# Two products without use behind the scores of five head pairs in the second attention

### Which function is being tuned?

```python
q = _split_heads(x @ Wq.T + bq)          # 16 heads of 16
k = _split_heads(x @ Wk.T + bk)
v = _split_heads(x @ Wv.T + bv)
scores = jnp.einsum('bhqd,bhkd->bhqk', q, k) / scale
scores = jax.nn.sigmoid(scores - mu) * jnp.exp(scores)
scores = scores / jnp.sum(scores, axis=-1, keepdims=True)
out = jnp.einsum('bhqk,bhkd->bhqd', scores, v)
return out.transpose(0, 2, 1, 3).reshape(b, s, h * hd) @ Wo.T + bo
```

### What does the change do?

Behind the scores of pairs 1 to 5 in the second pass, TensorE makes two more products: a 128 x 128 bf16 identity times 512 columns of bf16 weights, into the first bank of the area in which the weighed values are gathered later. Nothing waits for them and nothing reads what they leave; the first weighing of values starts that bank anew.

```diff
+                def idle_product():
+
+                    pe.matmul(pv_out[:, 0:2, :], identb[:], fqT[:], start=True, stop=True)
...
                             scores(b, u, p, S["s2_mm"])
+                            if 1 <= p <= 5:
+                                idle_product()
+                                idle_product()
                             if p == 6:
                                 weigh_values(b, u, 0)
```

### Where does the old version spend its time?

How to read it: one execution, slowest core, us unless ns; L and a number is a source line. 1 busy time by engine, 2 the same in 40 slices (tenths; PEclk the granted TensorE clock), 3 DMA queues, 4 the chain that set the end, 5 groups by cost and what they waited for, 6 DMA issues and landing times. The chain is left out here.

```text
span 824.0 us, 15994 instructions
## 1 busy us (share of the span) xinstructions
PE 723.3 (88%) x5608; PEld 574.6 (70%) x5608; DVE 450.3 (55%) x1136; ACT 349.0 (42%) x596; POOL 121.6 (15%) x166
## 2 busy tenths in 40 slices
PE   5687899999889999999999999996788998887546
PEld 4566677677767999999999999984455665564212
DVE  4455767767764442353222332233787778865677
ACT  2232453244324212221112222317588978898213
POOL 2010112221222030000001001003323321111000
PEclk8789999999998999999999999999789988989855
DMA  5969675376358466555555655646367534660002
GB/s 162 190 111 246 64 84 80 57 102 83 64 72 272 172 227 238 180 166 189 186 185 196 191 178 198 176 108 97 58 82 103 88 66 54 77 77 1 1 13 89
DMA packets 70710, 102.66 MB, mean 125 GB/s; under 512 B 8160, under 2 KB 58472, under 8 KB 70512
## 3 DMA queue, kind: packets, MB, share of 16 engines
q1 hardware_dynamic: 67504, 93.34, 50.9%
q0 software_dynamic: 3136, 8.40, 3.5%
HBM read 63.88 MB, written 12.58 MB: 93 GB/s over the span
## 5 line engine op out<-in xcount | busy, mean ns | idle before, releaser
L1841 PEld LDWEIGHTS psum<-arena 128*128 128x128 f32 x1248 | 144.9, 192 | 1.9
L1841 PE MATMUL psum<-arena 128*128 128x128 f32 x1248 | 146.1, 275 | 0.0
L1892 PE MATMUL psum<-arena 128*128 x624 | 141.3, 379 | 0.8 <-DVE arena L1390 0.8
L846 ACT ACTIVATE arena<-psum,arena 128x128 f32<-128x128 f32 x156 | 44.5, 368 | 194.5 <-PE psum L1841 114.9
L1892 PEld LDWEIGHTS psum<-arena 128*128 128x128 f32 x624 | 115.5, 190 | 15.3 <-issue 1.2
L1803 PE MATMUL psum<-arena 96*128 96x256 bf16 x512 | 84.3, 299 | 26.4 <-ACT arena L817 15.2
L1803 PEld LDWEIGHTS psum<-arena 96*128 96x128 bf16 x512 | 47.0, 103 | 62.5 <-ACT arena L817 27.2
L1372 DVE TENSOR_SCALAR arena<-psum,arena 128x128 f32<-128x128 f32 x156 | 43.9, 344 | 81.1 <-PE psum L1841 66.4
L1244 DVE TENSOR_TENSOR arena<-arena 128x1024 f32<-128x1024 f32 x64 | 80.0, 1315 | 5.5 <-ACT arena L816 3.5
L817 ACT ACTIVATE arena<-psum,neg_mu 128x1024 f32<-128x1024 f32 x64 | 68.8, 1119 | 14.0 <-PE psum L1803 8.3
L1390 DVE TENSOR_TENSOR arena<-psum,arena 128x256 f32<-128x256 f32 x39 | 16.6, 425 | 96.2 <-PE psum L1892 96.2
(11 more groups left out here) (293 smaller groups left out, 1155.3 us busy)
## 6 DMA issues: line engine op xcount, KB each, us to landing
arena<-in_L_ffn_w_dram SPq DMA_DIRECT2D x47, 1024.0 KB, 5.1
arena<-arena SPq DMA_DIRECT2D x192, 128.0 KB, 5.7
arena<-xg SPq DMA_DIRECT2D x39, 128.0 KB, 2.0
yg<-arena SPq DMA_DIRECT2D x39, 128.0 KB, 1.7
out_dram<-arena SPq DMA_DIRECT2D x8, 256.0 KB, 2.1
xg<-zeros SPq DMA_DIRECT2D x9, 128.0 KB, 2.7
arena<-in_x_dram SPq DMA_DIRECT2D x8, 128.0 KB, 7.1
arena<-in_L_ffn_b_dram SPq DMA_DIRECT2D x1, 1024.0 KB, 12.2
```

Of the source, the lines that this page charges most:

```text
L846: ins = act.activation(hidT[:, v, c, :], psum[:, 2 * v, c * P:(c + 1) * P], ACT.Relu, bias=b1c[:, v, c:c + 1])
L1841: mm = pe.matmul(psum[:, 2 * v + c // HALF, (c % HALF) * P:(c % HALF + 1) * P], w1b[:, i % W1_BUFS, d, c * P:(c + 1) * P], xtT[:, v, d, :] ...
L1892: mm = pe.matmul(y_bank, hidT[:, u, c, :], w2s[:, one(e), c, :].rearrange("p o n -> p (o n)"), start=(c == 0), stop=(c == HC - 1))
```

### What were the times without the change?

| what | before |
|---|---|
| median of 3 runs | 820.75 us (820.22 to 821.57) |
| the profiled execution's own time | 825.86 us |
| its span | 824.0 us |
| mean granted TensorE clock | 0.923 |
| TensorE matmul busy | 723.3 us (88%) |
| TensorE weight load busy | 574.6 us (70%) |
| VectorE busy | 450.3 us (55%) |
| ScalarE busy | 349.0 us (42%) |
| GpSimd busy | 121.6 us (15%) |

### Did it help?

New time over old: 0.9899, so faster.

The changed kernel takes 814.61 us (813.77 to 819.25, 5 runs) against 821.57 us (820.22 to 827.21, 5 runs) of the kernel before beside it: ratio 0.9899, 95% interval 0.9873 to 0.9926, faster by 1.0%. The two medians by themselves lie 6.96 us apart, which is 0.8%. The profiled execution of the changed kernel took 819.25 us, the slowest of its five (the others 813.77 to 815.70), with a span of 817.4 us at a mean granted clock of 0.939 (824.0 us at 0.923 before).

The account below looks back on a forecast made before the run. The prediction took no single engine to bound the second attention. Gains of 8.4 us in six batches, none in the first and about 0.5 in the last sum to 8.9: 820.75 becomes 812 us, range 808 to 817.

Parts of the forecast that it names:

- The clock is the cause: Second pass of the second attention: added products keep TensorE's clock at 1.00, where it had fallen to 0.50.
- its rivals: Set up for the experiments: added instructions act by order and moments, by how much of the array they use, or by amount.
- The products are free where they stand: Second pass, per pair: scores and two products take 0.90 us on TensorE, within ScalarE's 0.9 to 1.05; pass hardly longer.
- The cap by VectorE: Before a batch's last weighing: VectorE's multiplications end at 641.97, the weighing starts at 643.11, so at most 1.1 us returns.
- its size by kind of batch: Second pass: 1.1 us gained per sigmoid batch, 1.7 per exponential one, three batches of each.
- The sum: Three batches of each kind, in the second attention, give 8.4 us together.
- the last batch and the first: Ends of the second attention: the last batch gains about 0.5 us, the first, stalling for another reason, nothing.
- The price of the other way: Second pass: clock falls anyway, pairs take 1.8 us against 1.0, some three pairs in six batches; near 832 us; slower 0.08.

### Why was the prediction right, and where its terms were not?

The prediction was 812 us, 808 to 817, a gain of 8.9 us. Measured: 814.61 us against 821.57, a gain of 6.96 us; direction, cause and range held.

**The clock is the cause.** The prediction was that TensorE's clock falls to half in the second pass, where TensorE waits for ScalarE at every pair, that the dense work behind it is then slow, and that work without use in these waits keeps the clock up. With the change the granted clock is 1.00 (2.4 GHz) in every stretch of 10 us between 590 and 760 us, the first weighing of a batch takes 1.07 us in place of 1.90 to 1.94, and the six periods from VectorE's first multiplication in batch 1 to that in batch 7 go from 154.48 to 145.04 us. Two runs tell this from its rivals. With the same instructions on 8 columns in place of 512 the clock fell to 0.50 again, the six periods took 152.09 us, and the kernel 822.08 us against 823.22 of before. With 512 columns over one row of the array, TensorE's busy share in the second pass came to 1.00, the clock fell too, the six periods took 165.07 us, and the kernel 835.05 us. The Trainium skill, "TensorE: Matmul & The Clock Gate", Part 1, says that a block sets TensorE's clock to half or full by how busy TensorE has been. By the first of these runs the trace agrees; by the second, "busy" is not the busy time that the profile prints.

**The products are free where they stand.** The prediction estimated 0.90 us on TensorE for a pair's scores and two products, against ScalarE's 0.9 to 1.05. The pairs follow each other at 1.00 us in the traced sigmoid batch (631.15, 632.16, 633.16) and at 0.92 in the exponential one (656.56, 657.47, 658.39). That is ScalarE's pace: in either batch it takes its first seven pairs without a gap.

**The cap by VectorE was right, its size by kind of batch was wrong.** The prediction let a batch gain no more than the time by which the last weighing came behind the end of VectorE's multiplications. It took 1.1 us for sigmoid batches and 1.7 for exponential ones, from one batch of each. The gain does not go by the function: it was 0.99 to 2.23 us in sigmoid batches and 0.69 to 1.97 in exponential ones. In batches 1 to 5 it is how late the last weighing came behind the last multiplication before, less 0.09 to 0.16 us:

| batch | function in the second pass | last weighing behind the last multiplication, before, us | period before, us | period after, us | gain, us |
|---|---|---|---|---|---|
| 1 | exponential | 2.11 | 26.54 | 24.57 | 1.97 |
| 2 | sigmoid | 1.14 | 25.57 | 24.58 | 0.99 |
| 3 | exponential | 1.88 | 26.30 | 24.58 | 1.72 |
| 4 | sigmoid | 2.32 | 26.81 | 24.58 | 2.23 |
| 5 | exponential | 0.83 | 25.26 | 24.57 | 0.69 |
| 6 | sigmoid | 1.28 | 24.00 | 22.16 | 1.84 |

(In batch 6 the multiplications too had waited before: 10.56 us for all eight, 9.87 after.) Batch 4 in the trace of the kernel before, its multiplications and the last weighing:

```profile
683.59 10.32 DVE L1244 TENSOR_TENSOR arena<-arena 128x1024 f32<-128x1024 f32 x8 [0.35 <-ACT arena L817]
```

```profile
696.23 1.07 PE L1817 MATMUL psum<-arena 128*32 128x256 f32 x16
```

The multiplications end at 693.91 and the weighing starts at 696.23: 2.3 us could come back, and 2.23 did. The periods before differ because the clock fell and rose at another place of each batch (the second weighing took 1.94, 1.07, 1.38, 1.86, 1.07 and 1.31 us in batches 1 to 6); after, those of batches 1 to 5 agree within 0.01 us, and every weighing takes 1.07. The sum was a fair estimate by luck of the sample: 8.4 us expected, 9.44 measured. That VectorE is the cap was shown by leaving out half of its later multiplications: the six periods went on to 142.57 us, and the kernel to 809.21.

**The terms that missed are the last batch and the first.** The prediction gave the last batch a gain of 0.5 us and the first none. This is where the traces show the shortfall from the 8.9 us; the six periods gave more than expected. The last batch's eight multiplications did end 0.65 us sooner (9.54 us for all in place of 10.19), but the chain behind them ran at the lower clock in the trace after. The drain of the kernel after, from ScalarE's copy of the weighed values to the sum with the input:

```profile
761.40 1.01 ACT L898 COPY arena<-psum 128x1024 f32<-128x1024 f32 x1 [3.91 <-PE psum L1817]
...
762.47 1.97 PE L1957 MATMUL psum<-ident,arena 128*128 128x128 f32 x8 [1.12 <-ACT arena L898]
...
767.37 3.78 PE L1794 MATMUL psum<-w1T,w0T 128*128 128x256 f32 x8 [0.67 <-ACT w0T L909]
...
771.18 0.69 DVE L1476 TENSOR_TENSOR h<-psum,h 128x512 f32<-128x512 f32 x1 [5.66 <-PE psum L1794]
```

The two groups of products before:

```profile
772.19 1.09 PE L1953 MATMUL psum<-ident,arena 128*128 128x128 f32 x8 [1.12 <-ACT arena L898]
...
775.75 1.99 PE L1794 MATMUL psum<-w1T,w0T 128*128 128x256 f32 x8 [0.67 <-ACT w0T L909]
```

In all, the last batch lost 2.46 us. In the first batch the clock fell at 561 us, ten microseconds ahead of the first added product. A projection there took 3.17 us in place of 1.89, and the stage from the batch's first scores to VectorE's first multiplication 23.3 us in place of 21.6. After, and then before:

```profile
560.60 3.17 PE L1788 MATMUL psum<-arena,w1T 128*128 128x256 f32 x8
```

```profile
562.55 1.89 PE L1788 MATMUL psum<-arena,w1T 128*128 128x256 f32 x8
```

That the first batch gains nothing held in its second pass too. The added products ran there, but ahead of the seventh pair TensorE still waited 5.17 us for ScalarE, the granted clock was 0.50 from 582 us on, and the first weighing took 1.94 us, as before:

```profile
582.70 1.04 PE L1803 MATMUL psum<-arena 96*128 96x256 bf16 x4 [5.17 <-ACT arena L817]
...
583.66 1.94 PE L1817 MATMUL psum<-arena 128*32 128x256 f32 x16
```

Neither loss is shown to come from the change. From the last batch's first multiplication to the sum with the input it is 18.13 us in the kernel before and in a run with products in batches 1 to 6 alone, but 20.36 us with the same last batch and products in all others, and 20.27 us with products of 8 columns. Those two runs without products in the last batch took 816.14 and 814.81 us, no less than the 814.61 of the changed kernel. Open is whether products there make a slow drain likelier: it took 9.8, 9.8 and 7.6 us in the three traces that have them over the whole array, and 6.7 us three times and 8.9 us twice in the others. The first batch's stage is 21.6 us in six traces, the kernel before and five of the runs, 23.3 in the changed kernel and 24.4 in a run without products in that batch; the excess lies ahead of ScalarE's change of table (12.4, 14.1 and 15.2 us from the first scores to it), where no product has run yet. The period behind it, 0.66 us longer after, goes no more with the products: 25.45 us in that run without them in the first batch, 24.70 in one with them.

In both stages TensorE waits long for other engines, and the place at which the clock falls differs between the traces. The clock differs between executions of one program as well: twenty of the kernel before went from 820.14 us at a mean granted clock of 0.931 to 830.28 us at 0.914. Each program was traced once, and the trace of the changed kernel is of the slowest of its five executions; that of the kernel before, 825.86 us, is above its median too. All before the second attention, where no run changes anything, took 554.1 to 558.9 us in the eight traces. With one product per pair the trace has the same six periods and the same last batch (20.59 us), but 21.6 us in the first batch's stage, and its span is 813.9 us in place of 817.4. So the loss in the first batch need not be in the other executions. The Trainium skill, "TensorE: Matmul & The Clock Gate", Part 1, says that the monitor's window runs freely and is not set back when a kernel starts; these executions fit that and do not show it.

**The price of the other way was added up wrongly.** The prediction's way to a loss, that the clock falls all the same and a pair takes 1.8 us against 1.0, for three pairs in each of six batches, comes to 14.4 us by its own numbers, so to 835 us and not to the 832 it gave. With the products over one row the clock did fall, a pair took 1.93 us, and the kernel took 835.05 us against 823.22 of before beside it, 11.8 us more.

### What carries over to other kernels?

Where TensorE waits a little at every step for another engine, look at the granted clock of the dense work just behind: products without use in those waits, over all 128 rows as here, can pay for themselves, if at full clock they fit under the other engine's pace. In the first batch, where a wait of 5.17 us remained, they gave nothing. Size the gain before by the next engine that will stop it, in every repetition and not in one of each kind: the distance from that engine's last result to the instruction that needs it was, within 0.16 us, what five of the six batches gave back. Judge such a change by a repeated stage as well as by the total, since stages with long waits can move by 2 to 3 us without any change in them.

### What did the runs show of the hardware that was not expected?

- The profile's busy share does not tell whether the clock holds. With one product of 512 columns over all 128 rows per pair, TensorE's share was 0.82 in the second pass and the clock stayed at 1.00; with two over a single row the share rose to 1.00 and the clock fell to 0.50 within the pass.
- Half the filling was enough: six periods of 145.08 us with one product and 145.04 with two.
- Products over one row don't run as closely with the scores around them: at a clock of 1.00 a pair of scores and two such products took 1.08 us, where over 128 rows it fitted into 0.92.
- One program's executions differ in their clock: over twenty of the kernel before, the mean granted clock went from 0.914 (830.28 us) to 0.931 (820.14 us), a spread wider than the change's 6.96 us.
